# A fused attention block on one core: the product with V once per block of 128 queries, and three of four copies on ScalarE

### Which function is being tuned?

```python
# x: (4, 2048, 512) float32; 16 heads of 32; window: |i - j| <= 128
def reference(x, wq, bq, wk, bk, wv, bv, wo, bo, weight, bias):
    h = layernorm(x)
    q, k, v = (heads(h @ w.T + b) for w, b in ((wq, bq), (wk, bk), (wv, bv)))
    scores = q @ k.T * 32 ** -0.5 + window_bias
    x = x + merge(softmax(scores) @ v) @ wo.T + bo
    h = layernorm(x)
    w_scale = mean(abs(weight))
    ternary = sign(weight) * (abs(weight) > 0.5 * w_scale)
    i_scale = max(abs(h)) / 127
    return x + (clip(round(h / i_scale), -128, 127) @ ternary.T) * w_scale * i_scale + bias
```

### Which lines change?

The transposed probabilities get four buffers in place of two (`JOIN = 4`). TensorE no longer does a product with V in each slot: at the slots n > 4 with n % 4 == 1 it does those of four slots in a row, and VectorE then normalises all four with one operation. ScalarE copies heads 0, 1 and 2 of each slot, VectorE head 3 alone. The buffer `x1_early` is gone; the second stage has 18 input buffers in place of 16, eight of which lie in the transposed probabilities and are loaded once the last normalisation is done, and fewer are loaded ahead of the last transposition.

```diff
+DVE_COPIES, ACT_COPIES = (1, 3)
+JOIN = 4
-Y_IN = 16
-Y_EARLY = 6
+Y_IN = 18
+Y_FLAT = 8
-        probs_t = sb("probs_t", [P, 2, PT_W], F32)
+        probs_t = sb("probs_t", [P, JOIN, PT_W], F32)
-        x1_early = sb("x1_early", [P, Y_EARLY, D], F32)
...
+        def joined(n):
+            return n > JOIN and n % JOIN == 1
...
             sp.wait_ge(turned, BLOCKS * HEADS)
-            for p in range((Y_EARLY + CB) // 2, Y_IN // 2):
+            for p in range(CB // 2, (Y_IN - Y_FLAT) // 2):
+                load_y(p)
+            sp.wait_ge(att_done, BLOCKS * GROUPS // JOIN)
+            for p in range((Y_IN - Y_FLAT) // 2, Y_IN // 2):
                 load_y(p)
...
             def copy_even(n, parity, h, keys):
                 act.wait_ge(turned, n * HG + h + 1)
                 if h == 0:
-                    act.wait_ge(pv_done, count(n - 1))
-                nc.scalar.copy(probs_t[:, parity, h * WIN + keys[0] * P:h * WIN + keys[1] * P],
-                               t_bank[0][:, keys[0] * P:keys[1] * P]).then_inc(out_even, 1)
+                    act.wait_ge(pv_done, n // JOIN)
+                nc.scalar.copy(probs_t[:, n % JOIN, h * WIN + keys[0] * P:h * WIN + keys[1] * P],
+                               t_bank[h % 2][:, keys[0] * P:keys[1] * P]).then_inc(out_act, 1)
...
             def att_split(b, parity, u_before):
-                act.wait_ge(att_done, (b + 1) * GROUPS)
+                act.wait_ge(att_done, (b + 1) * GROUPS // JOIN)
...
                     exponential(n, parity, 0, keys)
                     if x_in_slot(s, last) is not None:
                         x_split(c, x_in_slot(s, last))
+                    if has_previous:
+                        copy_even(n - 1, 1 - parity, 1, keys_before)
                     exponential(n, parity, 1, keys)
...
-            def normalise(n, parity, g, block_parity):
-                dve.wait_ge(pv_done, n + 1)
-                dve.wait_ge(out_odd, (n + 1) * 2)
-                nc.vector.tensor_tensor(att[:, block_parity, g, :], o_bank[:, g * P:(g + 1) * P],
-                                        probs_t[:, parity, HG * WIN:PT_W], ALU.mult).then_inc(att_done, 1)
+            def normalise(k):
+                b, g = k * JOIN // GROUPS, k * JOIN % GROUPS
+                dve.wait_ge(pv_done, k + 1)
+                dve.wait_ge(out_dve, (k + 1) * JOIN * DVE_COPIES)
+                nc.vector.tensor_tensor(att[:, b % 2, g:g + JOIN, :],
+                                        o_bank[:, g * P:(g + JOIN) * P].rearrange("p (g r) -> p g r", r=P),
+                                        probs_t[:, :, HG * WIN:PT_W], ALU.mult).then_inc(att_done, 1)
...
-                    if not (first and s < 2):
-                        normalise(n - 2, parity, (s - 2) % GROUPS, ((s - 2) // GROUPS) % 2)
+                    if joined(n):
+                        normalise(n // JOIN - 1)
...
                     maximum(n, parity, 0, keys)
                     maximum(n, parity, 1, keys)
-                    if has_previous:
-                        copy_odd(n - 1, 1 - parity, 1, keys_before)
                     maximum(n, parity, 2, keys)
...
             def turn(n, parity, h, keys):
                 pe.wait_ge(exp_done, n * HG + h + 1)
-                if h % 2 == 0:
-                    pe.wait_ge(out_even, n * 2 + h // 2)
+                if h == 1:
+                    pe.wait_ge(out_dve, n)
                 else:
-                    pe.wait_ge(out_odd, n * 2 + h // 2)
+                    pe.wait_ge(out_act, n * ACT_COPIES + (h - 1 if h else 0))
...
-                    if not (first and s < 2):
-                        attend(n - 2, parity, q2, (s - 2) % GROUPS, half2, seen(phase, s - 2))
+                    if joined(n):
+                        for k in range(n - 1 - JOIN, n - 1):
+                            attend(k)
                     score(n, c, q, g, half, phase, keys)
```

More of the change, by code:

```diff
@@ L197, in preln_block_kernel @@
         turned = sem("turned")
-        out_even = sem("out_even")
-        out_odd = sem("out_odd")
+        out_act = sem("out_act")
+        out_dve = sem("out_dve")
         pv_done = sem("pv_done")
@@ L289, in stage_in @@
             return tile.rearrange("p (t n) -> p t n", t=KT)
+        flat_t = probs_t[:, :, :].rearrange("p a b -> p (a b)")
         stage_v = stage_in(probs[:, :, :].rearrange("p a b -> p (a b)")[:, 0:KT * D])
         stage = {"v": stage_v, "k": stage_in(probs_t[:, :, :].rearrange("p a b -> p (a b)")[:, 0:KT * D]),
-                 "q": x1_early[:, 0:KT, :], "o": stage_v}
+                 "q": stage_in(flat_t[:, KT * D:2 * KT * D]), "o": stage_v}
         weights = {"q": wq, "k": wk, "v": wv, "o": wo}
@@ L298, in preln_block_kernel @@
         late = probs[:, :, :].rearrange("p a b -> p (a b)").rearrange("p (b n) -> p b n", n=D)
-        y_in_pair = [home[:, i:i + 2, :] for home, n in ((x1_early, Y_EARLY), (x_in, CB), (late, Y_IN - Y_EARLY - CB))
+        late_t = flat_t[:, Y_AHEAD * D:(Y_AHEAD + Y_FLAT) * D].rearrange("p (b n) -> p b n", n=D)
+        y_in_pair = [home[:, i:i + 2, :] for home, n in ((x_in, CB), (late, Y_IN - CB - Y_FLAT), (late_t, Y_FLAT))
                      for i in range(0, n, 2)]
         y_in = [y_in_pair[i // 2][:, i % 2, :] for i in range(Y_IN)]
-        flat_t = probs_t[:, :, :].rearrange("p a b -> p (a b)")
         y_t = [flat_t[:, i * D:(i + 1) * D] for i in range(Y_AHEAD)]
@@ L396, in step @@
                                 sp.wait_ge(w_ternary, KT)
-                            for p in ([q] if q < CB - 1 else range(CB - 1, (Y_EARLY + CB) // 2)):
-                                load_y(p)
+                                for p in range(CB // 2):
+                                    load_y(p)
             def half_count(b, parity):
@@ L627, in _ @@
             copy_even(last_slot, last_slot % 2, 0, END)
+            copy_even(last_slot, last_slot % 2, 1, END)
             copy_even(last_slot, last_slot % 2, 2, END)
@@ L796, in copy_odd @@
                 dve.wait_ge(turned, n * HG + h + 1)
-                if h == 1:
-                    dve.wait_ge(pv_done, count(n - 1))
+                if h == 3:
+                    dve.wait_ge(pv_done, n // JOIN)
                 lo, hi = keys[0] * P, keys[1] * P
@@ L801, in copy_odd @@
                     hi = WIN + P
-                nc.vector.tensor_copy(probs_t[:, parity, h * WIN + lo:h * WIN + hi], t_bank[1][:, lo:hi]).then_inc(out_odd, 1)
+                nc.vector.tensor_copy(probs_t[:, n % JOIN, h * WIN + lo:h * WIN + hi], t_bank[1][:, lo:hi]).then_inc(out_dve, 1)
             def invert(n, parity):
@@ L877, in _ @@
             last_slot = BLOCKS * GROUPS - 1
-            normalise(last_slot - 1, 0, GROUPS - 2, 1)
             invert(last_slot, 1)
-            copy_odd(last_slot, 1, 1, END)
             copy_odd(last_slot, 1, 3, END)
-            normalise(last_slot, 1, GROUPS - 1, 1)
+            normalise(BLOCKS * GROUPS // JOIN - 1)
             last_unit = UNIT0 + (CHUNKS - 1) * len(FULL) + len(step_units(False, True))
@@ L1086, in turn, with attend @@
                 last.then_inc(turned, 1)
[L1088 to L1093, removed]
+            def attend(n):
+                c, t = divmod(n, SLOTS)
+                q, g, keys = t // GROUPS, t % GROUPS, seen(c % SEQ_CHUNKS, t)
+                slots, _ = window(q, c % 2, keys)
+                pe.wait_ge(out_act, (n + 1) * ACT_COPIES)
+                pe.wait_ge(out_dve, (n + 1) * DVE_COPIES)
+                pe.wait_ge(att_done, n // JOIN)
                 for j, k in slots:
@@ L1097, in attend @@
                         last = nc.tensor.matmul(o_bank[h * DH:(h + 1) * DH, g * P:(g + 1) * P], v[:, k, col:col + DH],
-                                                probs_t[:, parity, h * WIN + j * P:h * WIN + (j + 1) * P],
+                                                probs_t[:, n % JOIN, h * WIN + j * P:h * WIN + (j + 1) * P],
                                                 start=(j == keys[0]), stop=(j == keys[1] - 1), tile_position=(0, h * DH),
                                                 skip_group_check=True)
-                last.then_inc(pv_done, 1)
+                if n % JOIN == JOIN - 1:
+                    last.then_inc(pv_done, 1)
             def begin(kind, i, u, c, q):
@@ L1116, in step @@
                     has_previous = not (first and s == 0)
-                    q2, half2 = ((s - 2) // GROUPS, half) if s > 1 else (CB - 1, 1 - half)
                     keys, keys_before = seen(phase, s), seen(phase, s - 1)
@@ L1129, in step @@
                         i = x_in_slot(s, last_step)
-                        pe.wait_ge(att_done, count(n - 1))
+                        pe.wait_ge(att_done, max((n + JOIN - 1) // JOIN - 1, 0))
                         pe.wait_ge(normed, (c + 1) * CB + i + 1)
@@ L1150, in _ @@
             last_slot = BLOCKS * GROUPS - 1
-            attend(last_slot - 1, 0, CB - 1, GROUPS - 2, 1, END)
```

(4 more changed lines are left out.)

### What does the profiler show before the change?

The page is one execution under the profiler, slowest core; times in us unless marked ns, Lnnn a source line. Parts: engine busy times, 40 slices in busy tenths (PEclk is TensorE's granted clock), DMA queues, the critical chain, the costliest instruction groups (busy, mean ns, idle before and its releaser), DMA issues.

```text
span 1668.4 us, 44998 instructions
## 1 busy us (share of the span) xinstructions
PE 1615.7 (97%) x16440; PEld 1242.8 (74%) x16451; DVE 1329.6 (80%) x4042; ACT 1086.6 (65%) x2945; POOL 290.2 (17%) x476
## 2 busy tenths in 40 slices
PE   7999999999999999999999999999999999987598
PEld 6777787777777788777777778777777777765354
DVE  7688888878788878878787887888788887778587
ACT  3566666666666666666666666666666666666387
POOL 3121121112211111112211111211212111111100
PEclk9999999999999999999999999999999999999799
DMA  5000101010100101010010101011010101011298
GB/s 177 26 28 27 52 15 52 27 51 15 52 27 27 39 28 52 27 39 27 27 52 24 42 27 52 15 38 41 27 52 14 52 27 39 27 39 52 83 376 331
DMA packets 47960, 92.81 MB, mean 56 GB/s; under 512 B 3840, under 2 KB 3840, under 8 KB 47744
## 3 DMA queue, kind: packets, MB, share of 16 engines
q1 hardware_dynamic: 47744, 89.93, 15.7%
HBM read 56.37 MB, written 33.55 MB: 54 GB/s over the span
## 4 chain that ended last, share of the span: by engine, by line
PE 95%; DVE 2%; issue 1%; ACT 1%; DMA 0%; POOL 0%; SPq 0%; POOLq 0%; DVEq 0%; ACTq 0%
PE bank L1080 20%; PE bank L979 15%; PE bank L981 14%; PE bank L980 14%; PE bank L1097 12%; PE bank L1065 11%; PE bank L1180 4%; PE bank L1000 2%; PE bank L1084 2%; PE bank L1170 1%; PE bank L1177 1%; DVE keys_lo L691 1%; ACT probs L595 0%; ACT probs_t L588 0%; DVE probs_t L802 0%
## 5 line engine op out<-in xcount | busy, mean ns | idle before, releaser
L595 ACT ACTIVATE probs<-probs,neg_max 128x384 f32<-128x384 f32 (+1 forms) x1024 | 610.0, 599 | 15.5 <-DVE neg_max L816 14.0
L816 DVE CUSTOM_DVE_ANT_0 probs<-bank,mask 128x384 f32<-128x384 f32 (+1 forms) x1024 | 509.6, 535 | 59.5 <-PE bank L1065 56.5
L588 ACT COPY probs_t<-bank 128x384 f32<-128x384 f32 (+1 forms) x512 | 238.7, 466 | 426.9 <-PE bank L1080 426.4
L1080 PE MATMUL bank<-ident,probs 128*128 128x128 f32 x2944 | 422.9, 278 | 8.1 <-DVE probs_t L802 4.3
L1080 PEld LDWEIGHTS bank<-ident,probs 128*128 128x128 f32 x2944 | 332.9, 141 | 100.9 <-issue 54.5
L802 DVE COPY probs_t<-bank 128x384 f32<-128x384 f32 (+2 forms) x512 | 312.2, 610 | 68.8 <-PE bank L1084 65.7
L514 POOL COPY spread<-inv_sum 128x128 f32<-128x128 f32 x256 | 75.1, 293 | 1152.8 <-DVE inv_sum L806 1138.0
L1097 PE MATMUL bank<-probs_t,v 128*32 128x128 f32 x5888 | 214.1, 277 | 10.8 <-ACT probs_t L588 7.8
L1097 PEld LDWEIGHTS bank<-probs_t,v 128*32 128x32 f32 x5888 | 145.5, 109 | 101.0 <-issue 88.7
L595 ACT ACTIVATION_READ_ACCUMULATOR probs<-probs,neg_max 128x1 f32 x1024 | 194.6, 190 | 0.0
L823 DVE TENSOR_TENSOR att<-bank,probs_t 128x128 f32<-128x128 f32 x256 | 74.4, 290 | 95.9 <-PE bank L1097 89.5
(11 more groups left out here) (119 smaller groups left out, 2592.6 us busy)
## 6 DMA issues: line engine op xcount, KB each, us to landing
x_res<-in_L_attn_x_dram SPq DMA_DIRECT2D x64, 256.0 KB, 2.7
out_dram<-x_res SPq DMA_DIRECT2D x64, 256.0 KB, 2.1
out_dram<-v SPq DMA_DIRECT2D x32, 512.0 KB, 7.3
x_in<-in_L_attn_x_dram SPq DMA_DIRECT2D x15, 1024.0 KB, 5.5
x_early<-out_dram SPq DMA_DIRECT2D x12, 512.0 KB, 6.3
probs<-out_dram SPq DMA_DIRECT2D x12, 512.0 KB, 6.2
x_in<-out_dram SPq DMA_DIRECT2D x8, 512.0 KB, 6.3
x_in<-in_L_attn_x_dram SPq DMA_DIRECT2D x4, 256.0 KB, 3.7
```

Of the source, the lines that this page charges most:

```text
L588: nc.scalar.copy(probs_t[:, parity, h * WIN + keys[0] * P:h * WIN + keys[1] * P], t_bank[0][:, keys[0] * P:keys[1] * P]).then_inc(out_even, 1)
L595: nc.scalar.activation(probs[:, j, cols], probs[:, j, cols], ACT.Exp, bias=neg_max[:, j:j + 1], scale=-1.0, accum_out=row_sum[:, j:j + 1]) ...
L816: nc.vector.tensor_tensor_reduce(out=probs[:, j, cols], in0=scores[h][:, cols], in1=mask[:, cols], scale=-SCALE, scalar=FAR, op0=ALU.add, ...
L1080: last = nc.tensor.transpose(t_bank[h % 2][:, j * P:(j + 1) * P], probs[:, parity * HG + h, j * P:(j + 1) * P], ident[:, :])
```

### How long did it take before?

| | before |
|---|---|
| median time of 3 runs | 1666.87 us (1666.32 to 1667.99) |
| profiled execution: time, span | 1670.37 us, 1668.4 us |
| mean granted TensorE clock | 0.991 |
| TensorE busy | 1615.7 us (97%), 16440 instructions |
| VectorE busy | 1329.6 us (80%), 4042 instructions |
| ScalarE busy | 1086.6 us (65%), 2945 instructions |
| transfers | 92.81 MB, mean 56 GB/s |

### What was expected?

The prediction took TensorE to bound the attention stage, with the chain of waits on it for 95% of the span. It summed 1666.9 - 23 + 2 = 1646 us, between 1637 and 1658, with chance 0.86 of faster.

### Faster or slower?

Slower: a run takes 1.1% more time than it did.

The changed kernel takes 1685.07 us (median of 4 runs, 1683.78 to 1687.31), the kernel before 1667.43 us on the same chips (1666.32 to 1668.24): a ratio of 1.0107, with an interval of 1.0093 to 1.012. It is 18 us slower.

A forecast was written before the change was run, and what follows sets the result against it.

The forecast's parts named there:

- the other side of the sum: Costs in the attention stage: 0.03 us allowed in each of 64 joined slots, 2 us; ScalarE's third copy fits.
- ScalarE's third copy: Attention slots: 0.38 us more on ScalarE, 3.75 of about 5.0; copies end near 2.8 us, needed at about 3.1.
- the saving: TensorE in attention: fewer turns between full-array and four-strip products save 0.12 us net in each of 192 slots, 23 us.
- The rival: Attention: third copy late behind wide normalisation, 0.2 us in each of 256 slots, 51 us, 1697 us; slower: chance 0.07.
- The second stage: Last stage: reads start later, but transfers had nothing to do between 1570 and 1580 us; counted as 0.

### Why was the prediction wrong?

Forecast were 1646 us and a faster kernel; measured were 1685.07 us, 18 us slower than before. The step that failed is the other side of the sum. It allowed 0.03 us in each of 64 joined slots, 2 us in all, for everything that the moved work could delay, and looked for delay in the joined slots and at ScalarE's third copy. The waits that came in are about 38 us in the 14 middle chunks of 16 alone: the growth of 15 us and the 22 us that joining saved there. In the joined slots the term was too small: a projection's finish behind the wide normalisation, which the prediction named, cost 0.48 us a chunk of four joined slots, where it allowed 0.12. In the other slots the cost was put at nothing, and there lies most of it.

**The main cause.** All projection units use one bank, and after a K or Q unit it is handed back by two operations in turn, 0.69 us on ScalarE and 0.72 us on VectorE: 1.96 us from the unit's last matmul to the next unit's first. Before the change a product with V (0.79 us) stood in that time in every slot, and TensorE had 2.48 us of other work there. Joined, the product is missing after most units, and 1.68 us are left. TensorE waits 0.28 us after K0, K2 and Q0, and about 0.5 us after Q1 and K3, where VectorE comes late from other work. In the joined slots the products are there, but in VectorE's order the wide normalisation stands ahead of the remainder. VectorE sits idle for 2.56 us until the joined products end, normalises, and only then does the remainder, which costs 0.23 and 0.25 us more. Together that is 2.35 us a chunk, 33 us in the 14 middle chunks. Three runs show it from three sides. With the product put back into each slot and all else kept, the waits after K0, K2 and Q0 were gone and the time fell from 1685.1 to 1675.9 us, although the saving was given up too. With the remainder done ahead of the normalisation, only the waits of the joined slots went: 1675.1 us. With the bank handed back by ScalarE's copy alone (VectorE's remainder read another tile, so its values were not the reference's, in the same time and place), all of these waits went: 1666.9 us, a gain of 18 us, where the same edit on the kernel before gave 9 us.

The two operations stand in turn because the remainder is what ScalarE's rounded copy leaves: VectorE reads that copy and waits for it. In the trace the remainder always starts after the copy's end (855.24 after 855.20). A design with two independent reads would meet another bar: the Trainium skill, "PSUM — Partial Sum Buffer", section "PSUM bank collisions raise a hardware error", states that ScalarE and VectorE may not use one bank in the same partitions at once, even to read. No run here shows a collision.

**The saving was right.** 0.12 us net in each of 192 slots, 23 us, was forecast for leaving out the change of array form. The trace has four joined products in 2.76 us where four single ones took 3.16, and a direct way to the scores of 0.32 us: 0.40 us a block, 26 us. With TensorE released by ScalarE's copy in both kernels and two copies on each engine, joined beats unjoined by 14.6 us, and the rest of the 26 us lies in slots 0 and 12 (after Q1 and K3), where VectorE comes late: from the third transposition to the next projection half takes 0.97 and 1.31 us joined against 0.65 and 0.82 unjoined, 0.81 us a chunk. The Trainium skill, "TensorEngine Tiling (Array Packing)", section "Key Properties", says that a change of tiling mode drains TensorE. The trace is in line with that: each visit left out saved 0.13 us.

**That ScalarE's third copy fits was the next point.** It was judged by its share, 3.75 of 5.0 us, and by an end near 2.8 us against a need at 3.1. In a plain slot the trace bears this out: ScalarE's copy of head 1, the one that was added, ends 2.76 us after the scores' start, and the fourth transposition (of head 3) starts at 3.15. Putting the copies back to two and two alone gave 5.3 us (1679.8 us), most of it in the last chunk, where units are missing: TensorE's idle time there fell from 14.7 to 10.9 us. But the slack is not there in every slot, for the maximum stands behind the remainder after a K or Q unit. In slots 8, 10 and 14 (after K0, K2 and Q0) the copy ends at 3.16 us, and TensorE didn't notice only because the hand-back held its fourth transposition until 3.46. In slot 2, where ScalarE also splits a turned input first, the copy ends at 3.65 and cost TensorE 0.15 us. Once the bank is handed back early, this copy is the next wall, ahead of the fourth transposition: two and two copies then gave 22 us (1666.9 to 1645.1 us), four times as much as alone.

**The rival** named for a slower kernel, a late third copy with 0.2 us in each of 256 slots and 1697 us, had the sign but not the cause: with two and two copies the kernel stayed slower than before, and the waits on the remainder stayed in place. **The second stage** was counted at 0, and no cost shows: 117.1 and 117.0 us from the last scores to the end, in which the joined kernel also does the 32 matmuls that it was behind, about 1 us by estimate. This stretch took 115.9 to 118.6 us in the other runs, so 1 us can't be told from noise.

Not tried: a second bank for the projections, and moving VectorE's statistics out of the way of slots 0 and 12, where the joined kernel with the early release and two and two copies still loses 11 us in the middle chunks (14 times 0.81). The first chunk is 4.4 us shorter after the change; what that consists of was only read from the trace. Part of it, about 2.4 us by estimate, is that three slots' products with V fewer are done by its end.

### What carries over to other kernels?

Work on the busiest engine is also cover for the others: before moving a piece, list every wait that ends behind it, with the chain that must fit into the time left, above all the hand-back of a buffer that exists once. A share of busy time (71% on VectorE, 69% on ScalarE) says nothing of this; the distance between two uses of the bank does. And when two chains end close together, experiments on one at a time show less than both together: the early release of the bank gave 18 us and the copies put back gave 5 us one at a time, 40 us together.

### What did the runs show of the hardware?

In the last chunk TensorE waits more than elsewhere, and its granted clock falls. Four slots each, kernel before, then kernel after (PEclk, 0.93 and 0.86 here, is the granted clock as a share of the full one):

```profile
core 0: us, PE busy (x) PEld busy (x) DVE busy (x) ACT busy (x) POOL busy (x), PEclk, DMA share, GB/s
1492.49:1516.09 23.60, 17.99 (x214) 13.32 (x211) 18.10 (x58) 13.85 (x41) 3.67 (x6) 0.93 0.15 45
```

```profile
1504.40:1528.68 24.28, 18.55 (x211) 14.22 (x210) 16.22 (x50) 15.02 (x46) 3.67 (x6) 0.86 0.07 22
```

The joined run in these four slots, kernel after:

```profile
1510.43 0.88 PE L1089 MATMUL bank<-ident,probs 128*128 128x128 f32 x3 [3.52 <-ACT probs_t L596]
...
1511.45 4.73 PE L1108 MATMUL bank<-probs_t,v 128*32 128x128 f32 x96
1516.11 0.45 PE L1074 MATMUL bank<-keys_hi,queries_hi 32*128 32x384 f32 x4
```

TensorE was idle for 3.52 us up to 1510.43. In that wait the granted clock fell to the lower of its two levels, 1.2 in place of 2.4 GHz: it was 1.00 in 1506.90:1508.50 and 0.50 in 1508.60:1515.40. So most of a joined run ran at the lower level, and its 96 matmuls took 4.66 us and not 2.76. Joined, they lie together behind the wait. Over the whole last chunk (81.36 and 86.21 us) TensorE's idle time is 14.6 us before and 14.7 us after, while its busy time grew from 66.8 to 71.5 us. So the 4.8 us that the last chunk lost are not waiting: by estimate 1.3 us are matmuls moved into it, and most of the rest is clock. After the change 11.7 us of busy time lay at the lower level, before 3.4 us; at half the clock the difference costs 4.2 us, by estimate. Of the 5.4 us that two and two copies gave back there, 3.8 us are idle time and 1.6 us busy time, with 6.2 us at the lower level. These are single profiled executions; how often the clock falls differs from one to the next.
